# Two-layer sequence model on one core: pair products moved into the second half of the pipeline, the triangular solve done in two blocks without the last inversion level, matmuls of 8 rows widened to 128

## The diff under test

The group of steps PAIRS (masks, log decays, pair products, unit diagonal) goes from the end of the first half to the head of the second, with its tiles and banks moved. LEVELS loses 64. In place of the product with the full inverse the solve has three products: the upper block (c_top), the part below the diagonal times its result (c_low), and the lower block (c_X). cfT and rank_sb have 128 rows, zero beyond the first 8 or 9. The turn strings are written anew.

```diff
-LEVELS = [2, 4, 8, 16, 32, 64]
+LEVELS = [2, 4, 8, 16, 32]
...
+PROJECT += [("c_roots",)]
+PAIRS = [("c_gmask", 0), ("c_gmask", 1)]
 for gr in range(GROUPS):
-    PROJECT += [("c_logd", gr), ("c_prod", gr, 0), ("c_prod", gr, 1), ("c_unit", gr)]
+    PAIRS += [("c_logd", gr), ("c_prod", gr, 0), ("c_prod", gr, 1), ("c_unit", gr)]
     if gr + 2 < GROUPS:
-        PROJECT += [("c_gmask", gr + 2)]
-PROJECT += [("c_roots",)]
+        PAIRS += [("c_gmask", gr + 2)]
...
-APPLY = [("c_R", 0), ("c_X", 0), ("c_U", 0), ("c_O", 0), ("c_S",), ("c_o", 0), ("c_kS",), ("c_R", 1), ("c_X", 1),
+APPLY = [("c_R", 0), ("c_top", 0), ("c_low", 0), ("c_X", 0), ("c_U", 0), ("c_O", 0), ("c_S",), ("c_o", 0), ("c_kS",), ("c_R", 1), ("c_top", 1), ("c_low", 1), ("c_X", 1),
...
-SECOND_HALF = INVERT + APPLY + ATTEND + EXPERTS
+SECOND_HALF = PAIRS + INVERT + APPLY + ATTEND + EXPERTS
...
     "tensor": (
-        "yyyyyyyyyxyxyyyyyyxyyxyyyyyyyyyyyxyyyyxxyyyxxyxxyxxyxxyxxyyxxxxxxxxyyxxyyxxyxxxxyxxyyyyxyxxyxyyx"
-        "yxyyyyyyyyyyyxyyxyyxyyxyyxyyxyyxyyyyyxxxxxxxxxxxxxxxxx"),
+        "yyyyyyyyyyyyxxyyyyyyxyyxyyyyyyxxxyxxyyxxyyyyxxyyxxyyxxyyxxxyxxxxyxyxxyyxxxxyxxyxyxyyyyyxyyxxyyyx"
+        "yyxyyyyxyyxyxyyxyyxyxyyyxyxyyxyyxxyyyyyxx"),
...
-        w_dt = sb("w_dt", [RANK, CB * P])
+        w_dt = sb("w_dt", [P, CB * P])
-        rank_sb = sb("rank_sb", [RANK, T])
+        rank_sb = sb("rank_sb", [P, T])
-        cfT = sb("cfT", [9, T])
+        cfT = sb("cfT", [P, T])
...
             def c_unit(i, gr):
 
                 g.wait_ge(c_MT.h, c_MT.at(i, 4 * gr + 4))
-                g.tensor_tensor(unit_gate[:, gr:gr + 1], zero_col, zero_col, ALU.add)
+                g.sem_inc(unit_free, 1)
...
-                    t.matmul(bank(1, T), con[0:E0, C_SEL + m * P:C_SEL + (m + 1) * P], cfT[0:E0, :], start=True,
+                    t.matmul(bank(1, T), con[:, C_SEL + m * P:C_SEL + (m + 1) * P], cfT[:], start=True,
...
-            def c_X_(i, ch):
+            def c_top(i, ch):
                 if ch == 1:
                     keep_warm(4)
                 if ch == 0:
                     t.wait_ge(c_R0.h, c_R0.at(i, 1))
-                    t.wait_ge(c_TT.h, c_TT.at(i, NL * TILES))
+                    t.wait_ge(c_TT.h, c_TT.at(i, (NL - 1) * TILES + 1))
                 else:
                     t.wait_ge(c_R1.h, c_R1.at(i, 3))
-                per_head(3 + ch, lambda h: TTf[:, ch, h, :], R).then_inc(c_X.h, 1)
+                    t.wait_ge(c_TT.h, c_TT.at(i, NL * TILES))
+                t.sem_inc(released, 1)
+                for h in range(NH):
+                    last = t.matmul(PS[0:HALF, 3 + ch, h * DV:(h + 1) * DV], TTd[ch][0:HALF, h, :], R[0:HALF, h, :], start=True, stop=True)
+                last.then_inc(c_tp.h, 1)
+
+            def c_low_(i, ch):
+                keep_warm(7 - ch)
+                t.wait_ge(c_tx.h, c_tx.at(i, ch + 1))
+                t.sem_inc(released, 1)
+                for h in range(NH):
+                    last = t.matmul(PS[HALF:P, 3 + ch, 256 + h * DV:256 + (h + 1) * DV], MTc[ch][0:HALF, h, HALF:P], top_x[:, h, :],
+                                    start=True, stop=True)
+                last.then_inc(c_lp.h, 1)
+
+            def c_X_(i, ch):
+                keep_warm(7 - ch)
+                t.wait_ge(c_low.h, c_low.at(i, ch + 1))
+                t.sem_inc(released, 1)
+                for h in range(NH):
+                    last = t.matmul(PS[HALF:P, 3 + ch, h * DV:(h + 1) * DV], TTd[ch][HALF:P, h, :], R[HALF:P, h, :], start=True, stop=True)
+                last.then_inc(c_X.h, 1)
...
+            def c_top(i, ch):
+                s.wait_ge(c_tp.h, c_tp.at(i, ch + 1))
+                s.copy(top_x.rearrange("p h v -> p (h v)"), PS[0:HALF, 3 + ch, 0:256]).then_inc(c_tx.h, 1)
...
+            def c_low_(i, ch):
+                v.wait_ge(c_lp.h, c_lp.at(i, ch + 1))
...
+                v.tensor_tensor(R[HALF:P], R[HALF:P], PS[HALF:P, 3 + ch, 256:512].rearrange("p (h v) -> p h v", v=DV),
+                                ALU.add).then_inc(c_low.h, 1)
```

More of the change, by code:

```diff
@@ L50 @@
 C_MERGE = C_MASK2 + HALF
-C_GT = C_MERGE + HALF * (len(LEVELS) - 1)
+C_GT = C_MERGE + HALF * len(LEVELS)
 C_LE = C_GT + 128
@@ L71, in constants @@
     c[:, C_MASK2:C_MASK2 + HALF] = fold(((col % 2 == 1) & (row == col - 1)) | (row == col))
-    for n, s in enumerate(LEVELS[:-1]):
+    for n, s in enumerate(LEVELS):
         low = (row // (2 * s) == col // (2 * s)) & (row // s % 2 == 1) & (col // s % 2 == 0)
@@ L93 @@
 ROUTED += [("b_up", m) for m in range(BLK0 + 1)] + [("b_out",), ("b_res",)]
-PROJECT = [("c_norm",), ("c_norm2",), ("c_turn",), ("c_ba",), ("c_beta",), ("c_soft",), ("c_soft2",), ("c_gmask", 0), ("c_gmask", 1)]
+PROJECT = [("c_norm",), ("c_norm2",), ("c_turn",), ("c_ba",), ("c_beta",), ("c_soft",), ("c_soft2",)]
 PROJECT += [("c_proj", m) for m in range(12)]
@@ L123 @@
 FIRST_HALF = SCAN + ROUTED + PROJECT
-SECOND_HALF = INVERT + APPLY + ATTEND + EXPERTS
+SECOND_HALF = PAIRS + INVERT + APPLY + ATTEND + EXPERTS
 TURNS = {
     "tensor": (
-        "yyyyyyyyyxyxyyyyyyxyyxyyyyyyyyyyyxyyyyxxyyyxxyxxyxxyxxyxxyyxxxxxxxxyyxxyyxxyxxxxyxxyyyyxyxxyxyyx"
-        "yxyyyyyyyyyyyxyyxyyxyyxyyxyyxyyxyyyyyxxxxxxxxxxxxxxxxx"),
+        "yyyyyyyyyyyyxxyyyyyyxyyxyyyyyyxxxyxxyyxxyyyyxxyyxxyyxxyyxxxyxxxxyxyxxyyxxxxyxxyxyxyyyyyxyyxxyyyx"
+        "yyxyyyyxyyxyxyyxyyxyyxyyyxyxyyxyyxxyyyyyxx"),
     "vector": (
-        "yyyyyyxyxyyyxyyxyxyyxyxyyyyxyyyyxxxyyxyxxyxxxyxxxyxyxxyxyxxxxxyxxxyyxxyxxyxxyxxyxxxxyxyyxyxxxyxy"
-        "xyxxyxxyxxyxyxyyxxxxxxxxx"),
+        "xyyyyyyyyxyyyyxyyyxyxyyxyyxyyyyxyxyxxyxxyxyxyyxxyxyxxxyyxxxyxxxxxyxxyxyxxyxyxyxxxyxxxyyyxxyxyyxy"
+        "xxxxxyxxyyxxyxxxxxyyyyy"),
     "scalar": (
-        "yyyyyxyyxyyyyxxyyyyxyxyyyxyyyxyxyyxxxyxxxyxxyyxxyxxxxyyxyyyxxxyxyyyyxyyxyxyxyxyxyxyxyyxxxxxxxxxx"),
+        "yyyyxyxyxxyyyxyxyxxxyyxxyyyxxyxyxxxyxxxyxxyyyyyyxxxxyxyxyyxyyxxyxyxyxyyxyxyxyyxyxxxx"),
     "gpsimd": (
-        "xxxxxxxxxyxyxxyxxxxxxxxxxxx"),
+        "yyyyyyxyyxxxxxxxxxxxyyxyxxx"),
 }
@@ L277, in build @@
         sq = [wide[:, 2, 512 * n:512 * n + 512].rearrange("p (n t) -> p n t", n=2) for n in range(2)]
-        gmask = [wide[:, 3, 512 * n:512 * n + 512].rearrange("p (h t) -> p h t", t=P) for n in range(2)]
-        et = [wide[:, 4, 512 * n:512 * n + 512].rearrange("p (h t) -> p h t", t=P) for n in range(2)]
         v2 = wide[:, 7, 0:512].rearrange("p (n t) -> p n t", n=2)
@@ L301, in build @@
         inv = sb("inv", [P, 12, 512])
+        gmask = [inv[:, n].rearrange("p (h t) -> p h t", t=P) for n in (10, 11)]
+        et = [inv[:, n].rearrange("p (h t) -> p h t", t=P) for n in (2, 9)]
         TTd = [inv[:, n].rearrange("p (h t) -> p h t", t=HALF) for n in range(2)]
@@ L305, in build @@
         MTc = [mats[:, 0, 2 * n:2 * n + 2].rearrange("p g h t -> p (g h) t") for n in range(2)]
-        TTf = sb("TTf", [P, TILES, NH, P])
         R, kSd, U, Uw, S1 = [inv[:, 4 + n // 2, 256 * (n % 2):256 * (n % 2) + 256].rearrange("p (h v) -> p h v", v=DV) for n in range(5)]
         ou = inv[:, 7].rearrange("p (c h v) -> p c h v", c=TILES, h=NH)
+        top_x = inv[0:HALF, 6, 256:512].rearrange("p (h v) -> p h v", v=DV)
         o2s = kSd
@@ L334, in build @@
         released = sem("inversion_step_released")
+        unit_free = sem("diagonal_step_released")
         x_loaded = sig("x_loaded", 16)
@@ L379, in build @@
         c_TTp = sig("c_TT_ps", NL * TILES); c_TT = sig("c_TT", NL * TILES)
-        c_T = sig("c_T", (NL - 1) * TILES); c_Tp = sig("c_T_last_ps", TILES); c_Tl = sig("c_T_last", TILES)
+        c_T = sig("c_T", NL * TILES)
         c_kS = sig("c_kS_ps"); c_R0, c_R1 = sigs("c_R", 1, 3)
+        c_tp = sig("c_top_ps", 2); c_tx = sig("c_top", 2); c_lp = sig("c_low_ps", 2); c_low = sig("c_low", 2)
         c_X = sig("c_X_ps", 2); c_U = sig("c_U", 2); c_Uw = sig("c_Uw")
@@ L495, in _ @@
             g.memset(pad0[:], 0.0)
-            g.memset(TTf[:], 0.0)
+            g.memset(cfT[:], 0.0)
+            g.memset(rank_sb[:], 0.0)
             for n in range(2):
@@ L615, in a_xproj @@
                 s.mul(bcf[:], PS[0:3 * 2 * NS, 0, 0:T], 0.5).then_inc(a_bc.h, 1)
-                s.mul(rank_sb[:], PS[0:RANK, 0, T:2 * T], 0.5).then_inc(a_bc.h, 1)
+                s.mul(rank_sb[0:RANK, :], PS[0:RANK, 0, T:2 * T], 0.5).then_inc(a_bc.h, 1)
             def a_soft(i):
@@ L700, in c_logd @@
                     s.wait_ge(c_AT.h, c_AT.at(i, 2 * (gr - 1)))
-                s.activation(et[gr % 2].rearrange("p h t -> p (h t)"), bank(2), ACT.Exp).then_inc(c_et.h, 1)
+                s.activation(et[gr % 2].rearrange("p h t -> p (h t)"), bank(5), ACT.Exp).then_inc(c_et.h, 1)
             def keep_x(i):
@@ L705, in keep_x @@
                 s.copy(x2_kept[:], x[2][:]).then_inc(x_kept.h, 1)
[L707 to L711, removed]
             def lev_TT(i, l, ch):
-                if l + 2 < NL:
+                if l + 1 < NL:
                     s.wait_ge(c_T.h, c_T.at(i, (l + 1) * TILES + ch + 1))
@@ L717, in lev_TT @@
```

(59 more changed lines are left out.)

2 lines of the change are left out of this document (removed).

## The program it belongs to

```python
def step(S, inp):                       # H = 8 heads, DK = 128, DV = 32
    q_t, k_t, v_t, g_t, b_t = inp
    S = S * jnp.exp(g_t)[..., None, None]
    u = (v_t - jnp.einsum('bhk,bhkv->bhv', k_t, S)) * b_t[..., None]
    S = S + jnp.einsum('bhk,bhv->bhkv', k_t, u)
    o_t = jnp.einsum('bhk,bhkv->bhv', q_t, S)
    return (S, o_t)
...
# stage a: state-space scan (256 channels, 16 states); stage b: routed feed-forward, 8 experts, top 2
# stage c: gated delta rule; stage d: attention and 8 dense experts
```

## Where the time went without the edit

| | |
|---|---|
| time, median of 3 runs | 3089.29 us (3083.21 to 3091.03) |
| profiled execution, its own time | 3073.01 us |
| its span | 3071.2 us |
| PE busy | 2502.6 us (81%) |
| DVE busy | 2245.6 us (73%) |
| ACT busy | 1247.8 us (41%) |
| POOL busy | 641.2 us (21%) |
| mean granted TensorE clock | 0.906 |
| chain that ended last | PE 60%, DVE 18%, issue 13%, POOL 4%, ACT 3% |

### Profiler output for the unedited kernel

The page is one execution under the profiler, slowest core; times in us unless marked ns, Lnnn a source line. Parts: engine busy times, 40 slices in busy tenths (PEclk is TensorE's granted clock), DMA queues, the critical chain, the costliest instruction groups (busy, mean ns, idle before and its releaser), DMA issues.

```text
span 3071.2 us, 61542 instructions
## 1 busy us (share of the span) xinstructions
PE 2502.6 (81%) x22808; PEld 2004.1 (65%) x22808; DVE 2245.6 (73%) x5056; ACT 1247.8 (41%) x2761; POOL 641.2 (21%) x528
## 2 busy tenths in 40 slices
PE   2477978879887887978889797887988788897897
PEld 1166766757766576766757676575766657676686
DVE  1668777787877778787687877778787777877762
ACT  0233533435344253533425353243534424353342
POOL 0222122131212222122131212313121122202210
PEclk9869989989899898989989998998989989898998
DMA  4000000000000000000000000000000000000000
GB/s 119 2 2 3 2 8 3 7 3 7 2 3 8 2 7 3 6 2 3 7 3 7 2 3 8 3 7 3 7 2 3 7 3 7 3 4 5 1 5 2
DMA packets 24718, 21.52 MB, mean 7 GB/s; under 512 B 7210, under 2 KB 21443, under 8 KB 24403
## 3 DMA queue, kind: packets, MB, share of 16 engines
q1 hardware_dynamic: 24402, 17.14, 2.0%
HBM read 15.00 MB, written 2.13 MB: 6 GB/s over the span
## 4 chain that ended last, share of the span: by engine, by line
PE 60%; DVE 18%; issue 13%; POOL 4%; ACT 3%; SPq 1%; DMA 1%; DVEq 0%; POOLq 0%; ACTq 0%
PE banks L984 8%; PE banks L1160 8%; PE banks L1150 8%; PE banks L1034 6%; PE banks L918 4%; PE banks L927 3%; DVE wide L1332 3%; PE banks L976 3%; DVE wide L1344 2%; PE banks L855 2%; PE banks L962 2%; PE banks L1019 2%; PE banks L1026 2%; PE banks L897 2%; POOL lg L536 2%
## 5 line engine op out<-in xcount | busy, mean ns | idle before, releaser
L532 POOL TENSOR_TENSOR wide<-wide 128x512 f32<-128x512 f32 x128 | 243.5, 1902 | 872.5 <-DVE wide L1352 560.7
L1461 DVE SCALAR_TENSOR_TENSOR wide<-pad,conv,wide 128x256 f32<-128x256 f32 x864 | 389.1, 518 | 0.0
L984 PE MATMUL banks<-inv,mats 64*64 64x64 f32 x5120 | 198.0, 237 | 141.8 <-DVE inv L1505 104.6
L1344 DVE TENSOR_TENSOR_SCAN wide<-wide 128x1024 f32<-128x1024 f32 x128 | 308.4, 2409 | 1.9 <-ACT wide L634 0.3
L634 ACT ACTIVATE wide<-small,a_neg 128x255 f32<-128x255 f32 x512 | 217.8, 497 | 201.8 <-DVE wide L1344 198.9
L984 PEld LDWEIGHTS banks<-inv,mats 64*64 64x64 f32 x5120 | 185.2, 152 | 160.1 <-issue 159.2
L1150 PE MATMUL banks<-inv,up 128*128 128x256 f32 x1024 | 264.9, 387 | 0.0
L1160 PE MATMUL banks<-down,inv 128*128 128x128 f32 x2048 | 257.7, 277 | 0.0
L768 ACT ACTIVATE inv<-banks,up1b 128x256 f32<-128x256 f32 x512 | 215.0, 481 | 105.0 <-PE banks L1150 104.8
L1160 PEld LDWEIGHTS banks<-down,inv 128*128 128x128 f32 x2048 | 249.9, 192 | 5.8
L984 PE MATMUL banks<-inv 64*64 64x64 f32 x5120 | 189.0, 233 | 29.0 <-DVE inv L1513 28.9
(11 more groups left out here) (281 smaller groups left out, 5160.1 us busy)
## 6 DMA issues: line engine op xcount, KB each, us to landing
gates_bc<-gate_rows SPq DMA_DIRECT2D x32, 128.0 KB, 2.9
up<-in_W SPq DMA_DIRECT2D x1, 2048.0 KB
x<-in_x SPq DMA_DIRECT2D x16, 128.0 KB, 2.1
out<-xn_y SPq DMA_DIRECT2D x16, 128.0 KB, 1.9
wide<-in_wmod SPq DMA_DIRECT2D x2, 384.0 KB
con<-in_con SPq DMA_DIRECT2D x1, 724.0 KB
w_k<-in_Wk SPq DMA_DIRECT2D x1, 512.0 KB
w_q<-in_Wq SPq DMA_DIRECT2D x1, 512.0 KB
```

The source lines that it names most:

```text
L532: g.tensor_tensor(ypart[p % 2], r[:, 0:512], r[:, 512:1024], ALU.add).then_inc(a_yp.h, 1)
L984: last = t.matmul(PS[a:b, out, h * HALF:(h + 1) * HALF], weights(h, a, b), values(h, a, b), start=True, stop=True)
L1344: v.tensor_tensor_scan(state[st % 2], decay[st % 2], drive[st % 2], 0.0, ALU.mult, ALU.add).then_inc(a_h.h, 1)
L1461: v.scalar_tensor_tensor(dst, src, w, dst, ALU.mult, ALU.add).then_inc(c_conv.h, 1)
```

## Forecast, written ahead of the run

TensorE was taken to set the pace. Terms -171 - 86 + 108 + 43 + 40 - 60 gave -126 us, taken as -110 because VectorE fills the scan: 2980 us, with 2900 to 3070 holding it 8 times in 10.

## On the chip

Change in run time: -3.8%.

The changed kernel takes 2969.27 us (median of 4 runs, 2961.55 to 2973.28) where the kernel before took 3086.25 us beside it: a ratio of 0.9623, 95% interval [0.9609, 0.9638], so 3.8% faster. Its profiled execution took 2970.33 us, its span is 2968.5 us. The profiled execution of the kernel before, at 3073.01 us, is one of its quicker ones, so the two traces lie 102.7 us apart and the medians 117 us.

A forecast was written before the change was run, and what follows sets the result against it.

The forecast's parts named there:

- the widened matmuls: 8-row matmuls made 128 rows: little expected, 451 ns mean against 449; only a higher clock could gain.
- The wait ahead of the first level: TensorE's 104.6 us in 16 waits before the inversion's first level; next item's transposes and input projections fill 60 us.
- the last level: Last inversion level removed: on TensorE 56.9 + 36.1 + 35.3 us busy and 32.2 + 3.9 + 6.9 idle, together 171.3 us.
- TensorE sets the pace: In one turn of the loop TensorE is busy 151 of 180 us, VectorE 139; TensorE was taken as the bound.
- the small products of the block solve: Three groups of sixteen small instructions per half and item, 1536 in all, replacing removed work: 108 us added.
- the warming matmuls: Four more warming calls an item, 128 matmuls at 0.335 us: 43 us added.
- the products with the full inverse: Full 128-row products with TTf in the solve, removed: 85.6 us saved.
- The four new handovers: Block solve groups wait for each other through ScalarE or VectorE, four an item at about 0.6 us: 40 us added.
- VectorE as a bound of the scan: VectorE busy 7.5 to 8.0 of 8 us where scan runs beside the application; -110 us taken, not -126.
- The feared way to slower: Handovers queue behind 2.4 us scan instructions, cold clock, over 10 us an item: about 3140 us; slower had chance 0.10.

## Afterwards

### Why the prediction was right, and where its steps missed

**What made the kernel faster.** The gain is in the stretch of each turn from the pair products to the scan, 50.7 us before and 39.3 after in the mean over fifteen turns. The head of the next item (normalisation, transpose, projection, convolution) is worked in beside the pair products and in the wait for the first inversion level. With that alone undone by other turn strings, the kernel took 3093.2 us against 2969.3: all of the gain. VectorE's idle time from the pairs to its first scan multiplication is 17.8 us a turn before, 16.9 in that run, and 9.9 in the changed kernel.

**The shorter inversion is needed to keep it.** The changed kernel enters the scan with less of the inversion done, so more stands beside the scan, a stage that VectorE fills (45 of 48 us). With the last level gone that stage still takes 48.5 us in the mean. With the full inversion back it took 55.0 and 57.6 us in two orders of the steps, and the kernel 3098.8 and 3114.0 us. The block solve without the moved pairs was slower than the kernel before: 3192.7 and 3223.3 us. All of these have the matmuls at 128 rows, so they compare with the kernel before with only that widening, 3066.6 us: either part alone is a loss, in the orders tried, and both together give 97 us more. Their separate amounts do not add up, and are not to be read as shares. That no better order exists for either part alone is not shown.

**The step that failed most plainly: the widened matmuls.** The prediction put nothing in the sum for matmuls of 8 rows made 128, since both kinds took the same time (451 and 449 ns mean), and named a higher clock as the only way to gain. That way was the real one. With 8 rows put back, the changed kernel took 3030.0 us, 61 us more, all of it in the stretch with the experts. There TensorE, busy 12.00 of 12.00 us, was granted 0.57 of its clock, where with 128 rows it had 1.00. In the kernel before, widening alone gave 17 us (3066.6). Why it gave less there, and in which stretch, stays open: the clock was at 1.00 during most of its 8-row matmuls anyway, and its one trace has a span only 2.8 us below the one before.

**The wait ahead of the first level was undersized.** 60 of its 104.6 us were counted as filled; it fell to 6.6 us.

**The waits that grew were put at nothing.** The scan's spreads wait 134.3 us for VectorE, 59.9 before, and the transposes of the gated output 69.1 us, 7.1 before. Where the prediction's terms for waits come to -63 us (43 saved at the last level, 60 filled, 40 added), TensorE's idle time fell by 32.0 us.

**"TensorE sets the pace" does not hold as it was used.** The prediction added up TensorE's time, busy and idle. Yet with the full inversion back TensorE was busy only 34 us more and the kernel took 129.5 us more; with the head of the next item behind the first level again it was busy 24 us more and the kernel took 124 us more. VectorE's busy time moved by 10 and 8 us in these runs. So most of what they lost is idle time on each of the two engines, not work of either.

**The terms of TensorE's work were right.** For the small products of the block solve, 108 us were expected and 105.7 measured. For the warming matmuls, which keep TensorE busy ahead of steps that wait, 43 were expected and 35.6 measured. Removed from the page are 128.3 us of the last level and 85.6 of the products with the full inverse. These busy terms sum to -72.6 us (105.7 + 35.6 - 128.3 - 85.6); TensorE's busy time fell by 70.7.

**The four new handovers cost almost nothing where they stand.** 40 us were expected; the idle time ahead of the three products is 1.2 us in all. In the order of the steps a scan step or warming matmuls stand ahead of each, which is the likely reason. Part of what was saved comes back behind the scan: scan to pairs takes 87.6 us instead of 83.5 in the mean, with the longer wait for the gated output in it.

**VectorE as a bound of the scan held,** 48.2 and 48.5 us in the mean, and was the reason for taking -110 instead of -126 us. The prediction was 2980 us in 2900 to 3070; 2969.27 was measured. The direction and the two places named, the filled wait and the shorter inversion, were right. That the figure came so near is in part luck: the clock and the filled wait were put too low and the new handovers too dear, which all make the kernel faster than forecast, and the waits that grew, which no term held, took most of it back.

**The feared way to slower is real, but not here.** It was that handovers fall out of step with scan instructions, with a cold clock, for about 10 us a turn and 3140 us in all. In the kernel before with the block solve and the wide matmuls but the pairs left in place, the scan stage grew from 48.1 to 56.9 and up to 61.2 us, with the granted clock at 0.79 and 0.72 instead of 0.89.

### What to carry to other kernels

When two streams share in-order engines, cut the turn at fixed points and compare each stretch, in every turn. Here time was gained where the engine that sets a stretch stopped being idle. So lay the head of the next item into the longest chain of handovers, and see that what this displaces still fits beside the next full stage. Judge parts of such a change together; taken alone, a part can be slower than nothing. Look at the granted clock of a stretch, not only at durations, before calling a matmul of few rows free.

### What the runs showed of the hardware

A TensorE that is never idle can still run at the lower level of its clock, 1.2 GHz of 2.4. With 8-row fp32 matmuls among those of 128 rows, 12.00 of 12.00 us were busy at 0.57; with only the rows widened, 11.50 us were busy at 1.00, and the same 128-row pair of matmuls took 0.60 us instead of 1.06. In the first group of the run, behind the same 12 us (2.65 busy, clock 0.50), the clock stayed at 0.50 for all 8.20 us with 8 rows, and with 128 rows it was 0.74 in the mean of 5.40 us. The 8-row matmuls do not always hold the clock down: in the kernel before most of their groups ran at 1.00, and in the changed kernel with 8 rows one did. What decides between the two is open.

The Trainium skill, page "TensorE: Matmul & The Clock Gate", section "What's actually happening", says that throttled is the default state and that activity releases it. The traces agree for idle gaps: the first level behind a gap of 6.75 us took 3.37 us, at a granted clock of 0.58, and 2.08 us at 1.00 behind a short one. The busy stretch at 0.57 does not follow from busy time alone; there the measurement decides.

Taking work from TensorE can go with a slower TensorE: with the small products beside the scan in place of the last level, and the pairs left where they were, the clock of that stage fell from 0.89 to 0.79, and sixteen 64-row products took 1.9 us instead of 1.11. It does not always cost time: in the changed kernel the clock of the scan stage was lower too, 0.86 in the turn shown, and the stage took the same 48.1 us.
